# A factorization kernel's broadcast operand in two halves: xk written twice by ScalarE, field copies from two queues

### Which function is being tuned?

```python
def _L0_rec_ref(inputs, w0, w1, w2, b0, b1, b2):
    x0 = inputs
    xk = inputs
    params = [(w0, b0), (w1, b1), (w2, b2)]
    direct = []
    for idx, (W, b) in enumerate(params):
        z = jnp.einsum('bhd,bkd,hks->bsd', x0, xk, W) + b[None, :, None]
        z = jax.nn.relu(z)
        if idx != n_layers - 1:
            half = z.shape[1] // 2
            xk = z[:, :half, :]
            direct.append(z[:, half:, :])
        else:
            direct.append(z)
    logit = jnp.sum(jnp.concatenate(direct, axis=1), axis=-1)
    return logit
e = jnp.stack([tbl_0[ids[:, 0]], ..., tbl_38[ids[:, 38]]], axis=1)
z = _L0_rec_ref(e, L0_rec_w0, L0_rec_w1, L0_rec_w2, L0_rec_b0, L0_rec_b1, L0_rec_b2)
z = z.reshape(z.shape[0], -1)
h = jnp.concatenate([z, dense_ctx], axis=1)
h = jnp.maximum(h @ W_top1 + b_top1, 0.0)
h = jnp.maximum(h @ W_top2 + b_top2, 0.0)
y = h @ W_top3
```

### What was edited?

The two fields of a chunk now lie on partitions 0 to 63 and on partitions 64 to 127. xk is written to both halves in PSUM by two activations of ScalarE, and the doubling matmul, its matrix and its semaphores are gone. Each broadcast piece is copied by two DMAs of 64 partitions: SyncE's queue issues the lower one (and the copy of the field that stands alone), ScalarE's queue the upper one, behind its conversion of the last group of the piece. VectorE waits for both. The weights are laid out to match.

```diff
@@ -276,8 +276,6 @@
 
         z = [ps(f"z_bank{n}", [P, COLS]) for n in range(2)]
         xk = [None, ps("xk1", [P, COLS]), ps("xk2", [P, COLS])]
-        xk_once = sb("xk_once", [P, COLS])
-        twice = sb("twice", [P, P])
         wt1_ctx = sb("wt1_ctx", [P, HID1])
         context_now = sb("context_now", [P, P])
         x0_stack_now = ps("x0_stack_now", [PAIR_ROWS, COLS])
...
@@ -334,13 +330,28 @@
         y_ready, y_evac = sem("y_ready"), sem("y_evac")
         y_stored = sem("y_stored")
 
+        def source(i, row, q, dims):
+            at = x0t_dram[i, q, row, :]
+            return bass.AP(at.tensor, at.offset, dims)
+
+        def load_half(engine, i, q, k, half):
+
+            first = first_field(k)
+            n = min(PIECE, FIELDS - first - PIECE)
+            fields = x0_bcast[half * HALF:(half + 1) * HALF, k * PIECE:k * PIECE + n, :].rearrange("p c n -> p (c n)")
+            engine.dma_start(fields, source(i, first + half * PIECE, q, [[0, HALF], [1, n * COLS]]))\
+                .then_inc(bcast_loaded[k], 16)
+
+        def load_alone(engine, i, q):
+            engine.dma_start(x0_bcast[:, TWIN, :], source(i, ALONE, q, [[0, P], [1, COLS]]))\
+                .then_inc(bcast_loaded[0], 16)
+
         block = ctx.enter_context(nc.Block())
 
         @block.sync
         def _(sp):
             sp.dma_start(ids_all[:], t["ids"].rearrange("(i p) f -> p i f", p=P)).then_inc(ids_loaded, 16)
             sp.dma_start(ident[:], t["ident"]).then_inc(ident_loaded, 16)
-            sp.dma_start(twice[:], t["twice"]).then_inc(twice_loaded, 16)
 
             def store_x0t(i, pairs_used=None):
 
...
@@ -369,23 +376,14 @@
                     sp.dma_start(x0_stack[r * FIELDS:(r + 1) * FIELDS, :],
                                  source(i, 0, q, [[COLS, FIELDS], [1, COLS]])).then_inc(pair_loaded, 16)
 
-            def load_bcast(i, q, k):
-
-                first = first_field(k)
-                n = min(PIECE, FIELDS - first - PIECE)
-                pairs = x0_bcast[:, k * PIECE:k * PIECE + n, :].rearrange("p c n -> p (c n)")
-                sp.dma_start(pairs, source(i, first, q, [[0, HALF], [PIECE * COLS, 2], [1, n * COLS]]))\
-                    .then_inc(bcast_loaded[k], 16)
-                if n < PIECE:
-                    sp.dma_start(x0_bcast[:, TWIN, :], source(i, ALONE, q, [[0, P], [1, COLS]]))\
-                        .then_inc(bcast_loaded[k], 16)
-
             store_x0t(0)
             load_pair(0, 0)
             sp.wait_ge(w_made, 1)
             sp.wait_ge(w_twin_loaded, 16 * 2)
             for k in range(PIECES):
-                load_bcast(0, 0, k)
+                load_half(sp, 0, 0, k, 0)
+                if k == 0:
+                    load_alone(sp, 0, 0)
             sp.wait_ge(product_ready, START_GROUPS)
             load_pair(0, 1)
 
...
@@ -409,7 +407,10 @@
                     for k in range(PIECES):
 
                         sp.wait_ge(product_ready, number(i, second[(k + 1) * PIECE // GROUP - 1]) + 1)
-                        load_bcast(*((i, q + 1) if q < TILES - 1 else (i + 1, 0)), k)
+                        to = (i, q + 1) if q < TILES - 1 else (i + 1, 0)
+                        load_half(sp, *to, k, 0)
+                        if k == 0:
+                            load_alone(sp, *to)
 
             loads(0)
             with sp.Fori(1, BLOCKS - 1) as i:
...
@@ -443,7 +444,6 @@
                                         product_hi[0:r, at, 0:group.n, :].bitcast(fp32), ALU.subtract)\
                     .then_inc(lo_ready[ON_POOL], 1)
 
-            nc.gpsimd.memset(xk_once[0:HALF, :], 0.0)
             nc.gpsimd.memset(wt1_ctx[:, :], 0.0)
             nc.gpsimd.memset(context_now[:, :], 0.0).then_inc(zeroed, 1)
 
...
@@ -509,9 +509,10 @@
                     for j in range(2):
                         first = first_field(k) + j * PIECE
                         n = min(PIECE, FIELDS - first)
-                        act.dma_start(w[j:P:2, k * PIECE:k * PIECE + n, :], by_field[:, first:first + n, :])\
+                        act.dma_start(w[j * HALF:(j + 1) * HALF, k * PIECE:k * PIECE + n, :],
+                                      by_field[:, first:first + n, :])\
                             .then_inc(cin_w_loaded, 16)
-                act.dma_start(w[1:P:2, TWIN, :], by_field[:, ALONE, :]).then_inc(cin_w_loaded, 16)
+                act.dma_start(w[HALF:P, TWIN, :], by_field[:, ALONE, :]).then_inc(cin_w_loaded, 16)
             for l in range(3):
                 act.dma_start(bias[l][:], t[f"b{l}"].rearrange("(p a) -> p a", a=1)).then_inc(bias_loaded, 16)
 
...
@@ -578,8 +579,10 @@
 
 
                 act.wait_ge(product_used, contracted)
-                nc.scalar.activation(xk_once[HALF:P, :], z_of(q)[0:HALF, :], ACT.Relu,
-                                     bias=bias[layer][0:HALF, :]).then_inc(xk_once_ready[layer + 1], 1)
+                for half in range(2):
+                    last = nc.scalar.activation(xk[layer + 1][half * HALF:(half + 1) * HALF, :], z_of(q)[0:HALF, :],
+                                                ACT.Relu, bias=bias[layer][0:HALF, :])
+                last.then_inc(xk_ready[layer + 1], 1)
 
             def direct_0(i, q, z_now):
                 tile = TILES * i + q
...
@@ -630,6 +633,9 @@
             for group in START[0]:
                 if group.kind != WHOLE:
                     high_part(None, group)
+            act.wait_ge(x0t_stored, STORES)
+            for k in range(PIECES):
+                load_half(act, 0, 0, k, 1)
             feed(0, 1, START_GROUPS)
             direct_0(0, 0, z_of(1))
 
...
@@ -673,6 +679,12 @@
                         for group in layer:
                             if group.kind != WHOLE:
                                 high_part(i, group)
+                            if next_zeroth and group.layer == 2 and group.g % 2:
+                                to = (i, q + 1) if q < TILES - 1 else (i + 1, 0)
+                                if q == TILES - 1 and group.g == 1:
+                                    act.wait_ge(x0t_stored, STORES * (i + 2))
+                                act.wait_ge(product_ready, number(i, group) + 1)
+                                load_half(act, *to, group.c // PIECE, 1)
                             if group.g == EVAC_AFTER:
                                 then()
 
...
@@ -742,7 +754,7 @@
                 for group in layer:
                     if group.layer == 1 and group.c % PIECE == 0:
                         k = group.c // PIECE
-                        dve.wait_ge(bcast_loaded[k], 16 * (2 if k == 0 else 1) * (tile + 1))
+                        dve.wait_ge(bcast_loaded[k], 16 * (3 if k == 0 else 2) * (tile + 1))
                     if due and group.kind == ON_VECTOR:
                         low_part(i, due.pop(0))
                     multiply(i, group)
...
@@ -826,12 +838,6 @@
                     last = nc.tensor.transpose(side[0:n, q * P:(q + 1) * P], gathered_x[:, every], ident[:])
                 last.then_inc(turned, 1)
 
-            def feed_twice(layer, tile):
-
-                pe.wait_ge(xk_once_ready[layer], tile + 1)
-                nc.tensor.matmul(xk[layer][:, :], twice[:, :], xk_once[:, :], start=True, stop=True)\
-                    .then_inc(xk_ready[layer], 1)
-
             def low_passes(i, group, z_now, ends, used):
 
                 pe.wait_ge(lo_ready[group.kind], part_number(i, group) + 1)
...
@@ -882,8 +888,6 @@
                         late = group
                         if ends:
                             low_passes(i, late, z_now, True, 1)
-                    if group.g == feed_after:
-                        feed_twice(feed_layer, feed_tile)
 
             def dense_1(i):
                 pe.wait_ge(logits_ready, i + 1)
...
@@ -917,10 +921,8 @@
                 turn(0, half)
             pe.wait_ge(w_made, 1)
             pe.wait_ge(w_twin_loaded, 16 * 2)
-            pe.wait_ge(twice_loaded, 16)
             pe.wait_ge(zeroed, 1)
             contract(None, START[0], 0, 1)
-            feed_twice(1, 0)
 
             def work(i, first=False, last=False):
                 for q in range(TILES):
...
@@ -932,17 +934,12 @@
                     if q == 2 and not last:
                         turn(i + 1, 1)
                     if next_zeroth:
-                        contract(i, next_zeroth, tile + 1, q + 1, 0, 2, tile)
-                    else:
-                        feed_twice(2, tile)
+                        contract(i, next_zeroth, tile + 1, q + 1)
                     if q == 0 and not first:
                         dense_1(i - 1)
                     if q == 1 and not last:
                         turn(i + 1, 0)
-                    if next_zeroth:
-                        contract(i, second_layer, tile, q, 2, 1, tile + 1)
-                    else:
-                        contract(i, second_layer, tile, q)
+                    contract(i, second_layer, tile, q)
```

(10 more changed lines are left out.)

### Where does the old version spend its time?

The page is one execution under the profiler, slowest core; times in us unless marked ns, Lnnn a source line. Parts: engine busy times, 40 slices in busy tenths (PEclk is TensorE's granted clock), DMA queues, the critical chain, the costliest instruction groups (busy, mean ns, idle before and its releaser), DMA issues.

```text
span 2586.9 us, 32534 instructions
## 1 busy us (share of the span) xinstructions
PE 2476.9 (96%) x8896; PEld 1597.8 (62%) x8896; DVE 2244.9 (87%) x2042; ACT 1293.9 (50%) x1504; POOL 2130.7 (82%) x1303
## 2 busy tenths in 40 slices
PE   0599999999999999999999999999999999999998
PEld 0366666666666666666666666666666666666665
DVE  1599989899888989989899888989989899888986
ACT  1255545445455555545545455545545545455543
POOL 6698888888887888889888888988889888886654
PEclk9999999999999999999999999999999999999999
DMA  4757657566666647657566666647656666666631
GB/s 90 174 197 223 185 161 218 150 203 212 160 194 206 187 157 221 191 156 214 153 205 207 171 188 205 197 144 220 202 150 209 164 201 200 186 179 199 213 126 72
DMA packets 122575, 471.44 MB, mean 182 GB/s; under 512 B 26091, under 2 KB 58030, under 8 KB 82291
## 3 DMA queue, kind: packets, MB, share of 16 engines
q1 hardware_dynamic: 93520, 461.35, 58.6%
q0 software_dynamic: 19968, 5.15, 2.3%
q10 hardware_dynamic: 9059, 4.60, 0.7%
HBM read 463.34 MB, written 7.61 MB: 182 GB/s over the span
## 4 chain that ended last, share of the span: by engine, by line
PE 81%; DMA 10%; DVE 2%; POOL 2%; issue 2%; SPq 2%; ACT 1%; DVEq 0%; POOLq 0%; ACTq 0%
PE z_bank L864 31%; PE z_bank L840 15%; PE z_bank L877 15%; PE z_bank L879 14%; DMA x_bcast<-x0t_scratch 8%; PE xk L832 3%; PE side L896 2%; POOL gathered_x L434 2%; DMA x_stack<-x0t_scratch 1%; PE side L904 1%; DVE split_products L728 1%; DVE products L728 1%; ACT product_hi L574 1%; DMA x0t_scratch<-hid 0%; ACT direct L593 0%
## 5 line engine op out<-in xcount | busy, mean ns | idle before, releaser
L442 POOL TENSOR_TENSOR product_lo<-products,product_hi 128x1024 fp32r<-128x1024 f32 (+1 forms) x640 | 1522.6, 2397 | 288.0 <-ACT product_hi L574 276.4
L728 DVE TENSOR_TENSOR products<-xk,x_bcast 128x1024 f32<-128x1024 f32 x1024 | 1210.8, 1211 | 97.2 <-DMA x_bcast<-x0t_scratch 54.1
L574 ACT CAST product_hi<-products 128x1024 fp32r<-128x1024 f32 (+1 forms) x640 | 672.0, 1050 | 868.9 <-DVE products L728 839.5
L864 PE MATMUL z_bank<-products,w_whole 128*128 128x512 f32 (+2 forms) x2176 | 1026.0, 594 | 3.9 <-DVE products L728 3.7
L877 PE MATMUL z_bank<-product_hi,w_hi 128*128 128x512 f32 (+1 forms) x1920 | 853.9, 454 | 31.4 <-ACT product_hi L574 31.1
L840 PE MATMUL z_bank<-product_lo,w_hi 128*128 128x512 f32 (+1 forms) x1920 | 727.8, 460 | 2.2 <-POOL product_lo L442 2.2
L434 POOL DMA_INDIRECT gathered_x<-in_tbl,ids_now x624 | 601.9, 965 | 143.6 <-issue 129.3
L879 PE MATMUL z_bank<-product_hi,w_lo 128*128 128x512 f32 (+1 forms) x1792 | 704.7, 393 | 0.0
L864 PEld LDWEIGHTS z_bank<-products,w_whole 128*128 128x128 f32 (+2 forms) x2176 | 405.8, 189 | 313.8 <-issue 265.6
L840 PEld LDWEIGHTS z_bank<-product_lo,w_hi 128*128 128x128 f32 (+1 forms) x1920 | 355.6, 189 | 227.7 <-issue 129.5
L877 PEld LDWEIGHTS z_bank<-product_hi,w_hi 128*128 128x128 f32 (+1 forms) x1920 | 361.9, 189 | 189.3 <-issue 79.9
(11 more groups left out here) (34 smaller groups left out, 536.8 us busy)
## 6 DMA issues: line engine op xcount, KB each, us to landing
x_bcast<-x0t_scratch SPq DMA_DIRECT2D x256, 1024.0 KB, 9.6
x_pair<-x0t_scratch SPq DMA_DIRECT2D x128, 546.0 KB
x_bcast<-x0t_scratch SPq DMA_DIRECT2D x64, 768.0 KB
x_pair<-x0t_scratch SPq DMA_DIRECT2D x64, 468.0 KB
x_bcast<-x0t_scratch SPq DMA_DIRECT2D x64, 256.0 KB
x_stack<-x0t_scratch SPq DMA_DIRECT2D x192, 78.0 KB
gathered_x<-in_tbl,ids_now POOLq DMA_INDIRECT x624, 7.9
x0t_scratch<-x0t SPq DMA_DIRECT2D x16, 256.0 KB
```

Of the source, the lines that this page charges most:

```text
L442: nc.gpsimd.tensor_tensor(product_lo[0:r, at, 0:group.n, :], product_of(i, group, group.c, group.n), product_hi[0:r, at, 0:group.n, :].bit ...
L574: nc.scalar.copy(product_hi[0:r, at, 0:group.n, :], product_of(i, group, group.c, group.n))\
L728: last = nc.vector.tensor_tensor(product_of(i, group, c, n), a.unsqueeze(1).broadcast_to([r, n, COLS]), b, ALU.mult)
L864: last = nc.tensor.matmul(z_now, w_whole[0:r, place[which, c], :], product_of(i, group, c, 1)[:, 0, :], start=(c == 0), stop=(ends and lat ...
```

### How fast was the old version?

| | before |
|---|---|
| time, median of 3 runs | 2587.69 us (2586.69 to 2588.95) |
| the profiled execution: its own time | 2588.73 us |
| the profiled execution: span | 2586.9 us |
| TensorE matmul busy | 96% |
| VectorE busy | 87% |
| ScalarE busy | 50% |
| GpSimd busy | 82% |
| DMA, share of 16 engines, SyncE's queue | 58.6% |

### What happened to the run time?

The edit cost 19.3% of the run time.

| | before | after |
|---|---|---|
| time, median | 2587.19 us (2585.97 to 2588.95) | 3085.64 us (3082.29 to 3088.77) |
| ratio to before | | 1.193 [1.191, 1.195] |
| TensorE matmul busy | 2476.9 us | 2522.9 us |
| mean granted TensorE clock | 0.997 | 0.928 |
| VectorE waits for broadcast copies | 59.5 us | 646.6 us |

The kernel became 498 us slower; 2505 us was forecast. Both kernels moved 471.4 MB by DMA. First the page of the changed kernel: busy times, the DMA queues, the two activations that now write xk, and the issues of the broadcast copies with the time to landing. They answer to the earlier trace rows.

The account below looks back on a forecast made before the run. TensorE was taken to bound the steady state: 2588 less 115 us for the doubling matmuls plus 32 us for new waits gives 2505 us, 8 in 10 between 2462 and 2560; faster 0.84, within 0.2% 0.04, slower 0.12.

Parts of the forecast that it names:

- TensorE bounds the steady state: Whole kernel before: TensorE busy 2476.9 of 2586.9 us, almost all of its idle time in the start-up.
- I count 115 us: TensorE's order: removing 256 doubling matmuls, 134.3 us busy, saves 115 us because their ends overlap the next matmul.
- ScalarE's part: ScalarE: 128 repeated evacuations add 87 us and 320 copy issues about 186 us; near 1570 us, not the bound.
- the 320 issues: ScalarE's queue: issuing 320 upper copies at about 0.58 us each takes about 186 us.
- The path to slower that was named: ScalarE's order: copies hold it 2 us each, conversions and TensorE lose 2.2 us per tile; about 2615 us; slower 0.12.
- same bytes, in halves on two queues: Broadcast copies: with 115 us less on TensorE, they and VectorE limit nearly as tightly as TensorE.
- 32 us for all new waits: Waits on VectorE and the broadcast copies, once TensorE has less work, give back 32 us of the gain.
- waits of 46.3 us: TensorE's weight loads before the change: TensorE already waits 46.3 us there for GpSimd, and 40.8 us for ScalarE.
- the next limit: After the change, VectorE and its broadcast copies limit nearly as tightly as TensorE; VectorE already waits 54.1 us for copies.
- On two queues: Broadcast copies: the same bytes, in halves, go on two queues; no separate cost was given for the second queue.

### Why was the prediction wrong?

The forecast was 2505 us, 82 us below the kernel before; the changed kernel took 3085.6 us, 498 us above it. The step that failed is that the broadcast copies, cut into halves, were taken to move the same bytes at the same rate.

The main cause is which partitions one copy writes. A broadcast copy to partitions 0-63 or to 64-127 moved about 220 GB/s with all DMA engines busy; two copies of the same size that each wrote every second partition from 0 to 127 moved 399 to 422 GB/s, as the whole copy did (406 to 420). In the kernel before (2587.2 us), only cutting its copies into these halves gave 3114.7 us, and only cutting them into every second partition gave 2585.4 us, a ratio of 1.000. In the changed kernel with both copies of a piece on SyncE's queue, copies to the halves gave 3138.7 us and copies of every second partition 2552.9 us: 586 us from the partitions alone. (3114.7 and 3138.7 us are single executions; the differences of over 500 us are more than a hundred times the 2 to 5 us by which executions of one of the other runs differ.) Why two copies to different halves, in flight together on two queues, don't add up to the whole rate is not shown here.

The Trainium skill, page "SBUF — State Buffer", section "Door 1: The DMA port swizzle (why `[64,N]` ≈ `[32,N]`)", states that partitions 0 to 63 reach 8 of 16 DMA ports. It gives 196 GB/s for such a transfer of 1 MiB, with about 218 GB/s as the limit of a large one, and 328 GB/s for a transfer of 128 partitions, with 436 GB/s as the limit. The rates here, with several copies in flight, lie near the limits: 215 to 223 GB/s for halves on one queue in the kernel before, 406 to 420 GB/s for whole copies. The 232 and 253 GB/s of the changed kernel, halves on two queues, are above the limit given for 8 ports. Its section "Can I just issue two DMAs to hit both halves?" says that they serialize, at a gain of 6%. The gain is small here too: with halves in the changed kernel, windows of VectorE's wait show 232 and 253 GB/s on two queues and 211 to 231 GB/s on one, and the kernel took 3085.6 us on two and 3138.7 us on one.

The 498 us are put together from steps, each the difference of two runs:

| step | us |
|---|---|
| ScalarE writes xk twice, TensorE doubles nothing, whole copies | 2587.5 to 2552.2: -35 |
| each copy cut in two, every second partition, one queue | 2552.2 to 2552.9: +1 |
| the second copy on ScalarE's queue | 2552.9 to 2663.5: +111 |
| from every second partition to halves | 2663.5 to 3085.6: +422 |

The last two steps hang on their order: the second queue costs 111 us with every second partition and gains 53 us with halves, so halves cost 422 us on two queues and 586 us on one.

Point by point:

- "TensorE bounds the steady state" before: right, it was busy 96%.
- "I count 115 us" for the doubling matmuls: too much. TensorE's busy time fell by 87.0 us when they alone were taken away. The 134.3 us recorded for them hold time in which they overlap with other matmuls: one pair of them in the kernel before starts at 1287.03 us and is recorded for 1.02 us, and the next matmul starts at 1287.48 us.
- ScalarE's part was sized about rightly: 79.6 us for the second activations (87 forecast), and 0.50 us for an issue (0.58 forecast). That the 320 issues add to ScalarE's time (186 us forecast) was too careful: an issue was seen to run beside a conversion in progress. The path to slower that was named, copies holding ScalarE for 2 us each, didn't occur.
- The step that failed: the copies were taken as "same bytes, in halves on two queues", so at the same rate, with 32 us for all new waits. Their rate fell to little more than a half where it mattered, from 406 to 420 GB/s to 232 to 253 GB/s, and VectorE's wait for them went from 59.5 to 646.6 us. The kernel before had shown how little room there was: with all DMA engines busy at 406 to 420 GB/s VectorE still waited 4.77 us, at the start of the fourth tile of a block.
- Even with good copies the forecast was too low by 47 us (2505 against 2552). With whole copies the gain was 87 us of TensorE's time (115 forecast), and what was given back was 50 us of idle time on TensorE (32 forecast). The engine behind most of it was GpSimd, whose waits of 46.3 us the forecast named, while it took VectorE with its copies for the next limit: TensorE's matmuls waited 39.2 us for GpSimd's low parts, 2.2 before, and 20.4 us for VectorE's products, 3.7 before, while VectorE's waits for copies rose only from 59.5 to 72.7 us. GpSimd is busy 2132 of 2550 us, and its small gaps ahead of the gathers, 128 us in all, come on top. That GpSimd is now the limit is read from these waits; no run tested it.
- "On two queues" was taken as neutral: with the upper copies on ScalarE's queue the kernel took 110.6 us more. That was measured with copies of every second partition, whose rate is good (2663.5 against 2552.9 us). In the third tile of a block SyncE's queue holds stores and the copies of the pairs (the operand of layer 0) ahead of the lower broadcast copies, while ScalarE issues the upper ones of later pieces; VectorE, which needs both copies of the first piece, waited 10.4 instead of 4.5 us at the start of the fourth. In that stretch an upper copy landed 10.4 us after its issue and a lower one 15.1 us (medians). That later pieces overtake the first is read from this order; no run changed the order alone.
- The clock: its mean fell from 0.997 to 0.928. In the changed kernel it stood at 0.50 (1.2 GHz) in stretches after TensorE had idled for copies, and four matmuls took 3.78 in place of 1.88 us. TensorE's whole matmuls were busy 1095.7 us, 1026.0 before. How much of this is on the path wasn't separated from the copies' own wait.

### What carries over to other kernels?

Before a tile is laid out in halves of the partitions, look at which copies fill it: here copies to partitions 0 to 63 or 64 to 127 moved little more than half of what copies to all 128, or to every second partition, moved. The DMA share doesn't tell the two apart, it reads 1.0 for both; look at GB/s beside it. And before copies are spread over two queues, look at what each queue holds ahead of the copy that is needed first: here the second queue cost 110.6 us, it seems because the first copies stood behind bulk while later ones had a queue of their own.

### What was unexpected of the hardware?

Cutting a copy of 1 MB into two of 512 KB, each of 64 partitions with step 2, changed nothing (ratio 1.000 [0.999, 1.001]): neither the number of copies nor the 64 partitions cost anything, only that they lie side by side in one half. A block of neighbouring partitions across the middle, such as 32 to 95, wasn't tried. The copies of the pairs, in bands of 39 neighbouring partitions, are what SyncE's queue holds ahead of the broadcast copies in the third tile of a block, and the windows of the kernel before show 178 to 184 GB/s there (us, busy time and count of PE, PEld, DVE, ACT and POOL, then granted clock, DMA share and GB/s):

```profile
1284.00:1288.00 4.00, 4.00 (x15) 2.56 (x14) 4.00 (x4) 3.02 (x4) 3.86 (x3) 1.00 0.93 184
1288.00:1292.00 4.00, 4.00 (x16) 2.60 (x15) 4.00 (x5) 2.40 (x3) 3.99 (x3) 1.00 0.97 178
```

That is somewhat below the rate of the halves, with the DMA engines nearly always busy, just ahead of VectorE's longest wait; that it is the bands that hold the rate down is inferred, and whether a wider spread would speed them up wasn't tried.
